# The first group's bias table split on chip, its row stores moved ahead, and one-bank units in attention B

## The chip, the cores and the metric

The kernel runs on all 8 cores of one Trainium2 chip. The cores don't talk to each other: each takes one of two batches and 256 of its 1024 tokens as queries of the last layer, and computes the first layer whole for its batch. The metric is the device time of the slowest core, in microseconds.

## What is computed

The reference is a chain of layers over `x` of shape (2, 1024, 128) with 16 heads of 8 features. Those that do work here are attention A with a relative bias, a layer norm on what the feed-forward step leaves, and a causal attention B, each with a residual sum:

```
x = x + attn_a(layernorm(x), Wq, bq, Wk, bk, Wv, bv, rel_emb)
x = x + ffn(layernorm(x))
x = x + attn_b(layernorm(x), in_proj, out_proj)
x = x + ffn(layernorm(x))

scores = einsum('bhid,bhjd->bhij', q, k) / sqrt(8)
bias   = rel_emb[:, clip(i - j + 255)]
attn_a = softmax(scores + bias) @ v
```

The kernel takes the saturated end of the bias off, so that it differs from zero only in the blocks near and above the diagonal: a table of 4 blocks of 128 by 128 for each head.

## The kernel before, in words

**Tiling.** Attention A is cut into 16 groups `n`: four query chunks `c` of 256 tokens by four groups `g` of 4 heads. `place_of` (line 89) orders them so that chunk 0 and 1 of group 0 come first (`n` 0 and 1), then chunk 0 and 1 of group 1 (`n` 2 and 3), of group 2 (`n` 4 and 5), and so on; only these eight use the bias table. Each `n` has 16 steps (a block of 128 keys by two halves of the heads): TensorE makes the scores into one of three ring banks (L697), adds the table in three bf16 parts where it applies (L714), ScalarE exponentiates (L969), TensorE weighs the values (L732). The maxima that the softmax takes off are made ahead from a second set of scores, 16 units `score` for each `n` (L662): VectorE reduces them (L1166), with the f32 table added where it applies (L1173). All matmul operands are bf16 in three parts, which sum to f32.

**Order.** `program()` (line 117) writes one list, `PROGRAM`, which every engine walks in order, doing its own share. The units `score` of group `n + 2` start in slot 6 of group `n`, so group 1's rows (`n` = 2) are first needed in the middle of `n` = 0, and group 2's (`n` = 4) in the middle of `n` = 2, at the 65th `score` unit (16 for each `n`). `AT_STEP` (line 77) gives the slots of the later layers' units.

**Rows.** For the matmuls, the parts of `q` and `k` must lie as rows in a new order over partitions. For group 0 this is done on chip (`akrows`, `aqrows`: L631, L644, by selection matmuls). For groups 1 to 3 SyncE stores the parts into HBM (`store_rows`, L458: six stores for each piece, each as soon as its part is made) and loads them back (`load_k` L465, `load_q` L473). TensorE waits for a group's four loads at its first `score` unit.

**Tables.** POOL makes the bias rows `rel_d` and their three bf16 parts `rel_p`. SyncE stores `rel_d`, ScalarE's queue stores `rel_p` (L891). `load_bias` (L481) reads the f32 table `hankel` (1 MB: each partition reads the row shifted by one), `load_bias_parts` (L490) the parts `hankel_p` (1.5 MB) in the same way. Both have two buffers, `g % 2`.

**SyncE's order before**, all in one queue: f32 table of group 0; wait for the `rel_p` stores; parts of group 0; row stores for group 1; loads of group 1's rows; f32 table of group 1; `k` and `q0` row stores of groups 2 and 3; later weights; then, in the loop, parts of group 1, the `q1` stores, the loads of group 2's rows and its f32 table.

**Start on the other engines.** ScalarE casts first parts (L931, L934), VectorE and POOL take them off (`remain`: L1146 on VectorE, L1372 on POOL, as `ON_POOL` says). POOL adds the value bias to `x` (L1503) right after the layer norm. When the first group's maxima are reduced (L1184), POOL splits them (L1390), TensorE transposes them and the first step starts.

**Banks.** Units take turns in four PSUM banks (`BANK`, line 238); a unit of two banks is aligned to an even one. In attention B, `yT` (normed tokens transposed, own tokens, own residual rows) and `kqv` (keys, queries and values) take two banks each. For the inner chunks POOL splits `kq_f` into parts (`split`, L1425) after `kqv` is moved; in the last chunk VectorE does (`cut_kq`, L1239), and ten warm-up matmuls (L851) run ahead of the query rows (L786).

Of the kernel before, what the change touches and what calls it, by code (L numbers as in the profile page):

```python
# [26 lines left out]
ALU = mybir.AluOpType  # L27
# [3 lines left out]
P = 128  # L31
# [4 lines left out]
E = 128  # L36
# [40 lines left out]
AT_STEP = {"ln_x": 7, "ln_keys": 9, "ln_done": 13, "yT": 17, "kqv": 19, "split": 19, "kstore": 23, "qrows": 27,  # L77
# [39 lines left out]
def program():  # L117
# [51 lines left out]
    out += [(what, c) for what in ("ln_x", "ln_keys", "ln_done", "yT", "kqv", "split")]  # L169
# [27 lines left out]
ON_POOL = (("remain", "k0", 1), ("remain", "k1", 0), ("remain", "k1", 1), ("remain", "q1", 0), ("remain", "q1", 1))  # L197
ON_SCALAR = ("maxima", "xT", "q", "v", "aqrows", "yT", "kqv", "qrows", "bscore", "bweigh", "battT")
# [3 lines left out]
def by_scalar(unit):  # L202

    if unit[0] == "krows":
        return unit[2] == 1
    if unit[0] == "akrows":
        return unit[1:] != (1, 0)
    if unit[0] == "keysT":
        return unit[1] == 0
    if unit[0] == "bT":  # L210
        return unit[1] < CH - 1 or unit[2] % 2 == 0
    return unit[0] in ON_SCALAR


def banks_of(unit):
# [3 lines left out]
    return 2 if unit[0] in ("yT", "kqv", "krows") else 1  # L219
# [6 lines left out]
for _u in PROGRAM:  # L226
# [3 lines left out]
    if _u[0] in ON_SCALAR + ON_VECTOR + ("keysT", "akrows", "krows", "bT"):  # L230
# [10 lines left out]
def layers(nc, x_in, wq, bq, wk, bk, wv, bv, rel, in_projT, out_projT, ln_g, ln_b, own_in, mask_in, out):  # L241
    with ExitStack() as ctx:
# [48 lines left out]
        row_max = sb("row_max", [P, 2, 2 * 2 * CB, 3])  # L291
        mx = sb("mx", [P, 8])
# [74 lines left out]
        hankel_loaded = [sem("hankel_loaded0"), sem("hankel_loaded1")]  # L367
        hankel_p_loaded = [sem("hankel_p_loaded0"), sem("hankel_p_loaded1")]
# [38 lines left out]
        def loads_of(g):  # L407

            return g // 2 + 1

# [14 lines left out]
        def _(sp):  # L425
# [50 lines left out]
            def load_bias(g):  # L476

                if g >= 2:

                    wait_taken(sp, score_units(2 * g - 3)[-1])  # L480
                sp.dma_start(hankel[g % 2][:, :, :, :],  # L481
# [54 lines left out]
            sp.wait_ge(rel_p_stored, 48)  # L536
            sp.wait_ge(lead_stored, 32)
            load_bias_parts(0)
            store_rows("q0_next", ("q0",), 1, 2, PIECES["q0"])
            store_rows("k_next", ("k0", "k1"), 1, 2, slice(0, T))  # L540
            load_k(1)
            load_q(1, "q0", rows_loaded[1])
            load_bias(1)
            store_rows("k", ("k0", "k1"), 2, GROUPS, slice(0, T))
            store_rows("q0", ("q0",), 2, GROUPS, PIECES["q0"])
            load_later_weights()
            for what, *args in PROGRAM:
                if what == "maxima":
# [3 lines left out]
                    if n == 1:  # L552
                        load_bias_parts(1)
# [18 lines left out]
        def _(pe):  # L572
# [132 lines left out]
            def add_far_bias(n, jb):  # L705
# [3 lines left out]
                if jb == NB - FAR + CB * c:  # L709
                    pe.wait_ge(hankel_p_loaded[g % 2], 16 * loads_of(g))  # L710
# [34 lines left out]
            def make_yT(unit):  # L745
# [6 lines left out]
                for i in range(CB):  # L752
# [3 lines left out]
                    last = nc.tensor.matmul(ps[OWN * i:OWN * (i + 1), HALF:HALF + E], own[:, :], x[:, t, :],  # L756
# [3 lines left out]
            def make_kqv(unit):  # L760
# [5 lines left out]
                nc.tensor.matmul(ps[:, W:W + QB], wB[:, 0, :], yT[:, W:W + QB], start=True, stop=True)  # L766
                for i in range(CB):
                    last = nc.tensor.matmul(ps[:, HALF + P * i:HALF + P * (i + 1)], yT[:, P * i:P * (i + 1)], wB[:, 2, :],
# [79 lines left out]
            def warm(times):  # L848

                for i in range(times):  # L850
# [7 lines left out]
                    "maxima": make_maxima, "turn": make_turn, "yT": make_yT, "kqv": make_kqv, "krows": make_rows,  # L858
# [13 lines left out]
        def _(act):  # L872
# [13 lines left out]

            def store_relative():

                act.wait_ge(rel_split, 2)
                for j in range(3):  # L890
                    act.dma_start(bass.AP(rel_p_rows.tensor, RPAD * j, [[3 * RPAD, H], [REL_COLS, REL // REL_COLS],  # L891
# [680 lines left out]
```

## Time and profile before

| | us |
|---|---|
| median of 3 runs | 354.18 (353.09 to 354.24) |
| the profiled execution, its own time | 354.32 |
| its span on the slowest core (core 3) | 352.4 |
| spans of all cores | 344.9 to 352.4 |
| TensorE matmuls busy | 298.9 (85% of the span) |
| VectorE busy | 240.8 (68%) |
| ScalarE busy | 217.3 (62%) |
| POOL busy | 74.5 (21%) |

The span runs from the first to the last instruction of a core; 1.9 us of the execution's time lie outside it. A busy share is an average over very different stages: the start (to about 36 us), the sixteen groups of attention A with attention B's inner chunks between their steps (to about 307 us), and the last chunk of B alone. A line such as `L662 PE MATMUL work<-k,q 51*128 51x512 bf16` is a matmul at line 662 that writes `work` from `k` and `q`. In the timeline the columns are start, duration, engine, line, operation, and how many were merged; in brackets, how long the engine stood idle before and what released it. `SPq` is SyncE issuing a DMA: the duration is that of the issue, not of the transfer.

### The profile page before, as it was taken

Reading aid. Unit: us, or ns where it says so; the run is one execution under the profiler, and the core shown is the slowest. Engines: PE = TensorE matmul, PEld = TensorE weight load, DVE = VectorE, ACT = ScalarE, POOL = GpSimd, SP = SyncE. Lnnn points to the kernel's source line nnn. Section 1 sums busy time; section 2 is a strip of 40 time slices with the busy share of each in tenths; the row PEclk is TensorE's granted clock in tenths of the full one; section 3 lists DMA queues with packets and bytes.
Section 4 is the critical chain, followed back from the end, with each engine's and each line's share of the span. In section 5 each row is a group of like instructions: output and inputs, shape, how many; then the busy total and the mean of one; then the engine's idle time right before and its main releaser. Section 6 shows DMA issues by size and latency. Waiting matters only on the chain.

```text
span 352.4 us, 8332 instructions; the slowest of 8 cores (344.9 to 352.4 us)
## 1 busy us (share of the span) xinstructions
PE 298.9 (85%) x3213; PEld 133.5 (38%) x3213; DVE 240.8 (68%) x597; ACT 217.3 (62%) x431; POOL 74.5 (21%) x171
## 2 busy tenths in 40 slices
PE   6796719989989989998888997898888789798982
PEld 2432203333333324333434442333433344245661
DVE  6568706688598688779795788889769422245772
ACT  4642503777477486575765996687758789601960
POOL 7522002074256110112423110103040100020000
PEclk9989555999999999999989999999999999999997
DMA  4556266855164200000030300000013000000000
GB/s 99 103 89 189 76 187 171 255 163 191 32 163 131 85 19 25 16 14 1 9 84 3 92 3 7 0 4 3 2 28 70 3 3 2 6 0 2 2 2 4
DMA packets 22408, 20.59 MB, mean 58 GB/s; under 512 B 2910, under 2 KB 19038, under 8 KB 22370
## 3 DMA queue, kind: packets, MB, share of 16 engines
q1 hardware_dynamic: 21986, 20.02, 21.3%
q8 instruction: 25, 0.41, 0.5%
q14 instruction: 13, 0.11, 0.1%
q10 hardware_dynamic: 384, 0.05, 0.1%
HBM read 15.82 MB, written 4.25 MB: 57 GB/s over the span
## 4 chain that ended last, share of the span: by engine, by line
PE 39%; DVE 23%; issue 15%; DMA 10%; ACT 6%; POOL 3%; SPq 3%; ACTq 0%; POOLq 0%; DVEq 0%
DVE row_max L1166 14%; PE work L732 10%; PE work L714 8%; PE work L697 6%; PE work L662 5%; DMA q<-q_rows 4%; DMA rel_p_rows<-rel_p 3%; ACT probs L969 2%; DVE work L1173 2%; SPq L458 2%; DVE minus_bmax L1268 2%; DMA k_rows<-parts 2%; PE work L814 2%; PE work L826 1%; DMA x<-in_L_attn_a_x 1%
## 5 line engine op out<-in xcount | busy, mean ns | idle before, releaser
L969 ACT ACTIVATE probs<-work 128x512 f32<-128x512 f32 x256 | 142.5, 601 | 62.4 <-PE work L697 30.6
L1166 DVE TENSOR_REDUCE row_max<-work 128x1 f32<-128x512 f32 (+2 forms) x240 | 142.0, 630 | 47.0 <-PE work L662 46.1
L662 PE MATMUL work<-k,q 51*128 51x512 bf16 x256 | 85.4, 402 | 11.8 <-DMA q<-q_rows 8.8
L732 PE MATMUL work<-probs,v_aug 128*9 128x256 f32 x1024 | 82.0, 390 | 3.4 <-ACT outT L976 2.9
L697 PE MATMUL work<-q,k 51*128 51x256 bf16 x512 | 82.7, 280 | 1.2 <-ACT q L943 0.7
L697 PEld LDWEIGHTS work<-q,k 51*128 51x128 bf16 x512 | 27.3, 96 | 66.0 <-ACT probs L969 34.7
L1268 DVE TENSOR_REDUCE minus_bmax<-work 128x1 f32<-128x256 f32 (+3 forms) x32 | 26.0, 817 | 17.0 <-PE work L805 12.6
L1173 DVE CUSTOM_DVE_ANT_1 work<-work,hankel 128x512 f32<-128x512 f32 (+2 forms) x48 | 26.7, 562 | 8.5 <-PE work L662 8.5
L714 PE MATMUL work<-hankel_p,ident_b 128*128 128x512 bf16 (+1 forms) x144 | 32.0, 361 | 0.0
L662 PEld LDWEIGHTS work<-k,q 51*128 51x128 bf16 x256 | 23.4, 95 | 21.6 <-issue 10.6
L1406 POOL TENSOR_TENSOR x<-x,att 128x64 f32<-128x64 f32 x15 | 4.8, 318 | 125.0 <-DVE att L1196 111.8
L732 PEld LDWEIGHTS work<-probs,v_aug 128*9 128x9 f32 x1024 | 16.3, 88 | 33.2 <-issue 22.0
L1360 POOL TENSOR_TENSOR rstd<-var_eps,minus_half 128x2 f32<-128x2 f32 (+2 forms) x14 | 10.4, 742 | 66.3 <-DVE var_eps L1096 55.7
L1030 ACT ACTIVATE xT<-work,minus_bmax 128x256 f32<-128x256 f32 (+3 forms) x16 | 12.7, 796 | 13.4 <-DVE minus_bmax L1268 13.4
L804 PE MATMUL work<-k2b,q2b 128*128 128x512 bf16 (+1 forms) x48 | 14.1, 349 | 5.0 <-ACT xT L1030 1.7
L714 PEld LDWEIGHTS work<-hankel_p,ident_b 128*128 128x128 bf16 x144 | 12.6, 101 | 14.3 <-issue 6.6
L1030 ACT ACTIVATE xT_keys<-work,minus_bmax 128x256 f32<-128x256 f32 (+3 forms) x16 | 12.8, 800 | 6.5 <-DVE minus_bmax L1268 6.2
L851 PE MATMUL work<-k2b 128*128 128x512 bf16 x54 | 14.5, 433 | 1.7 <-POOL k2b L1435 1.7
L814 PE MATMUL work<-ident,xT_keys 128*128 128x128 f32 x80 | 12.0, 280 | 2.2 <-ACT xT L1030 1.2
L814 PE MATMUL work<-ident,xT 128*128 128x128 f32 x80 | 12.0, 280 | 1.2 <-ACT xT L1030 0.8
L814 PEld LDWEIGHTS work<-ident,xT_keys 128*128 128x128 f32 x80 | 8.7, 141 | 5.3 <-ACT xT L1030 2.1
L814 PEld LDWEIGHTS work<-ident,xT 128*128 128x128 f32 x80 | 8.6, 141 | 4.4 <-ACT xT L1030 1.4
(159 smaller groups left out, 322.0 us busy)
## 6 DMA issues: line engine op xcount, KB each, us to landing
hankel_p<-rel_p_rows SPq DMA_DIRECT2D x4, 1536.0 KB, 9.2
hankel<-rel_f_rows SPq DMA_DIRECT2D x4, 1024.0 KB, 12.5
q<-q_rows SPq DMA_DIRECT2D x14, 102.0 KB
k<-k_rows SPq DMA_DIRECT2D x6, 204.0 KB
kb_rows<-kq_parts SPq DMA_DIRECT2D x18, 64.0 KB, 2.0
k2b<-kb_rows SPq DMA_DIRECT2D x6, 192.0 KB, 3.5
k_rows<-parts SPq DMA_DIRECT2D x6, 128.0 KB
q_rows<-parts SPq DMA_DIRECT2D x6, 128.0 KB, 5.8
```

What stands on the lines that cost most here:

```text
L662: end(nc.tensor.matmul(ps[:, :], q2[rows, 2 * g + h // 2, q0:q0 + P], k2[rows, 2 * g + h // 2, HALF * kh:HALF * (kh + 1)], start=True, sto ...
L697: last = nc.tensor.matmul(dst[:, p], k2[rows, 2 * g + p, P * jb:P * (jb + 1)], q2[rows, 2 * g + p, W * c:W * (c + 1)], start=(p == 0), sto ...
L714: last = nc.tensor.matmul(dst[:, :, 0:P * blocks], ident_b[:, :], hankel_p[g % 2][:, r:GH:2, part, P * first:P * (first + blocks)], start= ...
L732: last = nc.tensor.matmul(acc[32 * h:32 * h + VW, 0:W], v_aug[:, jb, GH * g + h, :], probs[at % BUFS][:, r, W * p:W * (p + 1)], start=(jb ...
L804: nc.tensor.matmul(ps[:, k0:k1], q2b[c % 2][:, p, :], k2b[:, p, k0:k1], start=True, stop=True)
L814: last = nc.tensor.transpose(ps[:, P * jb:P * (jb + 1)], probs_b[p % 2][:, P * jb:P * (jb + 1)], ident[:, :])
L851: nc.tensor.matmul(ring[i % RING][:, :], zeros[:, 0:P], zeros[:, 0:HALF], start=True, stop=True)
L969: nc.scalar.activation(probs[at % BUFS][:, r, :], ring[s % RING][:, :], ACT.Exp).then_inc(exp_made, 1)
L1030: nc.scalar.activation(probs_b[p % 2][:, 0:keys], ps_of(unit)[:, 0:keys], ACT.Exp, bias=minus_bmax[:, c % 2, p:p + 1]).then_inc(unit_moved, 1)
L1166: last = nc.vector.tensor_reduce(maxima[:, kh:kh + 1], ps[:, 0:near], AX.X, ALU.max)
L1173: last = nc.vector.tensor_tensor_reduce(out=far, in0=far, in1=bias, scale=1.0, scalar=LOWEST, op0=ALU.add, op1=ALU.max, accum_out=maxima[: ...
L1268: nc.vector.tensor_reduce(minus_bmax[:, c % 2, p:p + 1], ps_of(unit)[:, 0:W * (c + 1)], AX.X, ALU.max, negate=True).then_inc(bmax_made, 1)
```

## The change

- Group 0's parts `hankel_p` are no longer loaded. Once `hankel` of group 0 is there, ScalarE casts it (`tcast`, first part), POOL takes that off (`tremain`), ScalarE casts the rest (second part) and POOL takes that off (third part), each in two halves of two heads. New units in the list place them among the first group's scores.
- SyncE stores group 1's rows right after the load of the first f32 table, and issues the `rel_p` stores itself, behind group 1's f32 table; then it waits for them and loads the parts of group 1.
- The value bias is added by POOL behind the first maxima instead of at the start. The first remainder of `k1` moves from POOL to VectorE; the one `akrows` unit of VectorE moves to ScalarE.
- `yT` takes one bank; `kqv` becomes `kq` and `vb`, one bank each. The split of keys and queries waits for `kq` alone. In the last chunk VectorE alone reads `kq`.

```diff
-AT_STEP = {"ln_x": 7, "ln_keys": 9, "ln_done": 13, "yT": 17, "kqv": 19, "split": 19, "kstore": 23, "qrows": 27,
+AT_STEP = {"ln_x": 7, "ln_keys": 9, "ln_done": 13, "yT": 17, "kq": 19, "vb": 21, "split": 19, "kstore": 23, "qrows": 27,
...
-    out += [("remain", "q0", 1), ("v", 0), ("k", 1), ("akrows", 0, 0), ("cast", "k1", 0), ("aqrows", 0), ("akrows", 1, 0)]
-    out += [("remain", "k1", 0)] + first[:2] + [("cast", "k1", 1), ("remain", "k1", 1), ("aqrows", 1)] + first[2:5]
-    out += [("xT", 1)] + first[5:8] + [("akrows", 0, 1), ("akrows", 1, 1)] + first[8:10] + [("v", 1)] + first[10:13]
+    out += [("remain", "q0", 1), ("v", 0), ("k", 1), ("akrows", 0, 0), ("cast", "k1", 0), ("remain", "k1", 0)]
+    out += [("aqrows", 0), ("akrows", 1, 0)] + first[:2] + [("cast", "k1", 1), ("remain", "k1", 1), ("aqrows", 1)]
+    out += [("tcast", 0, 0), ("tcast", 0, 1), ("tremain", 0, 0), ("tremain", 0, 1)] + first[2:5] + [("xT", 1)] + first[5:8]
+    out += [("akrows", 0, 1), ("akrows", 1, 1), ("tcast", 1, 0)] + first[8:10] + [("v", 1), ("tcast", 1, 1)]
+    out += [("tremain", 1, 0), ("tremain", 1, 1)] + first[10:13]
...
-ON_POOL = (("remain", "k0", 1), ("remain", "k1", 0), ("remain", "k1", 1), ("remain", "q1", 0), ("remain", "q1", 1))
+ON_POOL = (("remain", "k0", 1), ("remain", "k1", 1), ("remain", "q1", 0), ("remain", "q1", 1))
...
-    return 2 if unit[0] in ("yT", "kqv", "krows") else 1
+    return 2 if unit[0] == "krows" else 1
...
             load_bias(0)
-            sp.wait_ge(rel_p_stored, 48)
-            sp.wait_ge(lead_stored, 32)
-            load_bias_parts(0)
             store_rows("q0_next", ("q0",), 1, 2, PIECES["q0"])
             store_rows("k_next", ("k0", "k1"), 1, 2, slice(0, T))
+            sp.wait_ge(lead_stored, 32)
             load_k(1)
             load_q(1, "q0", rows_loaded[1])
             load_bias(1)
+            sp.wait_ge(rel_split, 2)
+            for j in range(3):
+                sp.dma_start(bass.AP(rel_p_rows.tensor, RPAD * j, [[3 * RPAD, H], [REL_COLS, REL // REL_COLS], [1, REL_COLS]]),
+                             rel_p[:, j, :]).then_inc(rel_p_stored, 16)
+            sp.wait_ge(rel_p_stored, 48)
+            load_bias_parts(1)
             store_rows("k", ("k0", "k1"), 2, GROUPS, slice(0, T))
...
                     if n == 1:
-                        load_bias_parts(1)
                         store_rows("q1", ("q1",), 0, GROUPS, PIECES["q1"])
...
+                    if g == 0:
+                        pe.wait_ge(table_cast, 4)
+                        pe.wait_ge(table_left, 4)
...
+            def cast_table(part, i):
+                if part:
+                    act.wait_ge(table_left, i + 1)
+                    nc.scalar.activation(table_part(i, 1), table_rest[:, i], ACT.Copy).then_inc(table_cast, 1)
+                else:
+                    act.wait_ge(hankel_loaded[0], 16)
+                    nc.scalar.activation(table_part(i, 0), table_of(i), ACT.Copy).then_inc(table_cast, 1)
...
+            def remain_table(part, i):
+                pool.wait_ge(table_cast, 2 * part + i + 1)
+                if part:
+                    pool.wait_ge(table_left, i + 1)
+                whole, to = (table_rest[:, i], table_part(i, 2)) if part else (table_of(i), table_rest[:, i])
+                nc.gpsimd.tensor_tensor(to, whole, table_part(i, part), ALU.subtract).then_inc(table_left, 1)
...
-                wait_taken(pool, ("kqv", c))
+                wait_taken(pool, ("kq", c))
...
+                if n == 0:
+                    add_value_bias()
```

## Rows read from the trace of the kernel before

**Rows 1.** The page's slices, each 8.8 us: granted clock in tenths of full.

```profile
PEclk9989555999999999999989999999999999999997
```

**Rows 2.** Chain of waits, first 60 us: start, us, what.

```profile
11.27 10.77 DMA rel_p_rows<-rel_p
...
30.50 6.71 DMA k_rows<-parts
...
38.51 12.83 DMA q<-q_rows
```

**Rows 3.** Windows of core 3: length, then busy us of each engine, clock, DMA.

```profile
42.60:51.40 8.80, 0.07 (x1) 0.00 (x0) 1.26 (x4) 0.60 (x1) 0.00 (x0) 0.50 0.73 199
51.40:61.40 10.00, 9.93 (x51) 3.19 (x55) 6.26 (x16) 2.91 (x5) 2.33 (x6) 0.51 0.60 167
61.40:67.80 6.40, 6.40 (x58) 2.49 (x57) 2.80 (x6) 4.04 (x7) 0.00 (x0) 1.00 1.06 326
81.20:96.50 15.30, 14.84 (x144) 5.62 (x139) 11.19 (x32) 9.43 (x18) 4.38 (x19) 1.00 0.37 120
```

**Rows 4.** Timeline of the start, POOL, VectorE and ScalarE.

```profile
11.53 2.36 POOL L1503 TENSOR_TENSOR x<-x,bias_v 128x1024 f32<-128x1024 f32 x1 [1.54 <-ACT y L883]
...
12.88 1.55 DVE L1146 TENSOR_TENSOR rest<-qk_f,parts 128x512 f32<-128x512 f32 x1 [0.70 <-ACT parts L934]
...
14.95 0.67 DVE L1146 TENSOR_TENSOR rest<-qk_f,parts 128x512 f32<-128x512 f32 x1
...
21.60 1.15 POOL L1372 TENSOR_TENSOR parts<-rest,parts 128x512 bf16<-128x512 f32 x1 [0.74 <-ACT parts L931]
...
32.99 0.28 POOL L1390 TENSOR_SCALAR mx_wide<-mx 128x8 bf16<-128x8 f32 x1 [10.23 <-DVE mx L1184]
...
36.97 2.06 ACT L969 ACTIVATE probs<-work 128x512 f32<-128x512 f32 x4 [0.51 <-PE work L697]
```

**Rows 5.** Spans of the cores: us, mean granted clock; the second slowest.

```profile
core 1: 351.9 us, clock 0.953
```

**Rows 6.** Timeline of SyncE's queue, 39 to 72 us.

```profile
39.40 2.39 SPq L481 DMA_DIRECT2D hankel<-rel_f_rows  x1
...
50.36 3.76 SPq L458 DMA_DIRECT2D q_rows<-parts  x6
...
57.63 7.47 SPq L458 DMA_DIRECT2D q_rows<-parts  x6
65.15 1.06 SPq L465 DMA_DIRECT2D k<-k_rows  x2
...
69.06 2.51 SPq L481 DMA_DIRECT2D hankel<-rel_f_rows  x1
```

**Rows 7.** The page's DMA issues: count, KB each, us to landing.

```profile
kb_rows<-kq_parts SPq DMA_DIRECT2D x18, 64.0 KB, 2.0
```

**Rows 8.** Landing of the `hankel` loads issued at 10.7, 39.4 and 69.1 us.

```profile
DMA to landing us min/median/max: 10.7/10.7/10.7
...
DMA to landing us min/median/max: 14.5/14.5/14.5
...
DMA to landing us min/median/max: 12.3/12.3/12.3
```

**Rows 9.** Timeline of ScalarE: a copy of 1024 columns.

```profile
328.17 1.01 ACT L1004 ACTIVATE k2b<-work 128x1024 bf16<-128x1024 f32 x1
```

**Rows 10.** Line 662 up to its 65th matmul: core 3, then core 1.

```profile
L662 PE MATMUL work<-k,q x65: 372/387/631, 20.6 to 84.9; 51*128 51x512 bf16 x65
...
L662 PE MATMUL work<-k,q x65: 372/386/631, 19.3 to 81.3; 51*128 51x512 bf16 x65
```

**Rows 11.** TensorE's waits, 165 to 310 us: total, times, longest.

```profile
PE work L670 <- POOL mx_parts L1398: 1.6, 1, 1.6
...
PE work L765 <- DVE row_max L1166: 1.5, 2, 0.9
```

**Rows 12.** Timeline of TensorE in the last chunk: ten warm-up matmuls.

```profile
318.20 2.32 PE L851 MATMUL work<-k2b 128*128 128x512 bf16 x10
```

More of the change, by code:

```diff
@@ L168, in program @@
     out += [("turn", NG - 1)] + rest + [("warm", 30)]
-    out += [(what, c) for what in ("ln_x", "ln_keys", "ln_done", "yT", "kqv", "split")]
+    out += [(what, c) for what in ("ln_x", "ln_keys", "ln_done", "yT", "kq", "vb", "split")]
     out += [("warm", 10), ("qrows", c), ("krows", c, 0)]
@@ L205, in by_scalar @@
         return unit[2] == 1
-    if unit[0] == "akrows":
-        return unit[1:] != (1, 0)
+    if unit == ("kq", CH - 1):
+        return False
     if unit[0] == "keysT":
@@ L409, in loads_of, with table_of, table_part @@
             return g // 2 + 1
+        def table_of(i):
+            return hankel[0][:, 2 * i:2 * i + 2].rearrange("k h b q -> k h (b q)")
+        def table_part(i, part):
+            return hankel_p[0][:, 2 * i:2 * i + 2, part, :]
         def wait_probs_bT_free(engine, c, p):
@@ L755, in make_yT, with make_kq @@
                     nc.tensor.matmul(ps[:, W + OWN * i:W + OWN * (i + 1)], y[:, t, :], own[:, :], start=True, stop=True)
-                    last = nc.tensor.matmul(ps[OWN * i:OWN * (i + 1), HALF:HALF + E], own[:, :], x[:, t, :],
+                    last = nc.tensor.matmul(ps[OWN * i:OWN * (i + 1), W + QB:W + QB + E], own[:, :], x[:, t, :],
                                             start=True, stop=True)
                 end(last)
-            def make_kqv(unit):
+            def make_kq(unit):
                 c = unit[1]
@@ L765, in make_kqv, with make_vb @@
                 nc.tensor.matmul(ps[:, 0:W], wB[:, 1, :], yT[:, 0:W], start=True, stop=True)
-                nc.tensor.matmul(ps[:, W:W + QB], wB[:, 0, :], yT[:, W:W + QB], start=True, stop=True)
+                end(nc.tensor.matmul(ps[:, W:W + QB], wB[:, 0, :], yT[:, W:W + QB], start=True, stop=True))
+            def make_vb(unit):
+                ps = begin(unit)
                 for i in range(CB):
-                    last = nc.tensor.matmul(ps[:, HALF + P * i:HALF + P * (i + 1)], yT[:, P * i:P * (i + 1)], wB[:, 2, :],
+                    last = nc.tensor.matmul(ps[:, P * i:P * (i + 1)], yT[:, P * i:P * (i + 1)], wB[:, 2, :],
                                             start=True, stop=True)
@@ L885, in normalise @@
                 last.then_inc(y_by_scalar, 1)
[L887 to L891, printed above, removed]
-                                                                      [1, REL_COLS]]), rel_p[:, j, :])\
-                       .then_inc(rel_p_stored, 16)
             def move_keysT(unit):
@@ L984, in move_yT, with move_kq @@
                     act.wait_ge(stored, 16 * (c - 1))
[L985 to L987 removed]
+                nc.scalar.activation(x_own[c % 2][:, :], ps[0:QB, W + QB:W + QB + E], ACT.Copy).then_inc(unit_moved, 1)
+            def move_kq(unit):
                 c = unit[1]
[L989 removed]
                 wait_made(act, unit)
@@ L1331, in _ @@
                     max_b(item)
-                elif item in UNIT and not by_scalar(item):
-                    {"akrows": use_akrows, "keysT": use_keysT, "k": use_k, "score": use_score, "turn": use_turn,
+                elif item in UNIT and not by_scalar(item) and what != "kq":
+                    {"keysT": use_keysT, "k": use_k, "score": use_score, "turn": use_turn,
                      "krows": use_krows, "bT": use_bT, "bturn": use_bturn, "project": use_project}[what](item)
@@ L1511, in _ @@
                     later_constants(*args)
+                elif what == "tremain":
+                    remain_table(*args)
                 elif what == "turn":
```

50 lines of the change are left out of this document (24 added, 26 removed).

## The prediction

> **What bounds the kernel now.** I read the page's slices first, then the chain of waits, then the windows around the gap that it shows, and last the SyncE queue. In the slices the granted clock stands at half (1.2 of 2.4 GHz) in slices 4 to 6, about 35 to 61 us [rows 1]; elsewhere TensorE is dense. The chain of the first 60 us is almost all transfers [rows 2]: the three stores of `rel_p` (landed at 22.04 us), a line of row stores that SyncE could only issue behind that wait, their landing (37.21 us), and the loads of group 1's rows, which end at 51.34 us, 14.1 us after SyncE could issue the first of them. TensorE meets that load in order: from 42.6 to 51.4 us it is busy for 0.07 us of 8.8, and it then works 10 us at half clock before the clock comes back [rows 3]. A group of the same sixteen steps with the same bias table costs 15.3 us at full clock (81.2 to 96.5 us, same rows); the first group's run from the first exponential at 36.97 us [rows 4] to 67.8 us, 30.8 us. So 15.5 us are lost in the first group: 8.8 us of wait and about 6.7 us of clock. Only core 3 (352.4 us, the slowest) is told so far; core 1 is next with 351.9 us [rows 5].
>
> **The change, part by part.** The sum is made on core 3's profiled execution: 352.4 us of span, 354.32 us in all (1.9 us around it), 0.04% above the median of 354.18 us.
>
> *Rows ahead of the parts.* The 1.5 MB load of `hankel_p` for group 0 goes, and with it SyncE's wait for `rel_p`. The twelve row stores are then issued as their data come. The last waits for the second remainder of `k1` on POOL, which ends at 22.75 us [rows 4]; so it is issued by 23.4 us (a store takes about 0.6 us of issue, as six take 3.76 us [rows 6]). It lands after 2.0 us at the least (a 64 KB store alone [rows 7]) and 6.7 us at most (before, behind the big load [rows 2]): 25.4 to 30.1 us. I take 27.7, in the middle, since the stores still follow a 1 MB table load that lands at about 21.4 us [rows 8]. With the same 14.1 us, group 1's rows land at 41.8 us (39.5 to 44.2), against 42.6 us where TensorE reaches them. The wait of 8.8 us falls to 0 to 1.6 us, and TensorE stays busy, so the clock should come back earlier too.
>
> *Table parts on chip.* Added: four casts of 1024 columns on ScalarE and four subtractions of 1024 columns on POOL. ScalarE takes 1.01 us for 1024 columns [rows 9], so 4.0 us, placed where it waits for TensorE now. POOL takes 2.36 us for 1024 columns of two inputs and 1.15 us for 512 [rows 4], so 2.3 each, 9.2 in all. The first cast can start near 22.2 us, after the table landed; then POOL goes 23.3, 25.6, 28.2 (third cast, behind the half of `k` rows), 30.5 and is done at 32.8 us. POOL idles there now, 10.23 us until 32.99 us [rows 4], when the first maxima need it. The cover is just enough: 0 us taken; if the table lands 1 us later, or each step takes 2.9 us, group 0 starts up to 2.5 us later. The moved remainder of `k1` (0.67 us on VectorE against 1.15 on POOL [rows 4]) and the one unit of `k` rows that moves from VectorE to ScalarE roughly cancel on VectorE: 0. The value bias leaves the start; beside its 2.36 us a VectorE subtraction took 1.55 us instead of 0.67 [rows 4], so up to 0.9 us of the start is gained, which waits again for ScalarE and for the table: 0, with 0.9 as the other end. It now runs behind the first maxima, ahead of the `q1` remainder, which is needed some 8 us later.
>
> *What is late next.* `rel_p` is now stored by SyncE, behind the load of group 1's table, and SyncE waits for it before group 1's parts, the rows of groups 2 and 3, the weights and the `q1` rows. Before, that table was issued at 39.40 us and landed 14.5 us later [rows 6, 8], at 53.9 us: 16.7 us after the row stores. The small stores land about 0.6 us behind the table when they share the queues (22.04 against 21.4 us [rows 2, 8]); nearest rows, so 17.5 us behind 27.7: 45.2 us. The Trainium skill, DMA: Bandwidth & Descriptors, section on queues, rings and completion order, says that each DMA engine takes the descriptors of one issuer's ring in order and turns between the rings of different issuers; by it the move from ScalarE's ring to SyncE's speaks against the change, and the store cannot pass the table. From there SyncE issues the parts, six `k` stores that are held by them (as the `q1` stores were behind the same load: 7.47), `q0` (3.76), the weights and the parts (3.5, from the end of `q0` at 54.12 to 57.63), `q1` (3.8) [rows 6]: group 2's loads start at 63.8 us, against 65.15 now. The whole head start is used up there.
>
> Group 2's rows: loads from 65.15 us; the table behind them, issued at 69.06, landed after 12.3 us at 81.4 [rows 6, 8]. Group 1's rows landed 2.6 us ahead of their table (51.34 against 53.9), so group 2's are put at 78.8, 13.6 us after issue. TensorE's 65th score, the first of that group, ran at 84.9 us [rows 10]: 6.1 us of slack. After: 63.8 + 13.0 (a little less traffic ahead) = 76.8 us (73.5 to 79). TensorE would be there earlier: group 0 starts at 36.9 as before; seven steps to 42.6; nine more at full clock take 9/16 of 15.3, 8.6 us, at half clock 16.4 us (51.4 to 67.8, [rows 3], mixed); so group 0 ends at 52 to 59 us, and the 65th score comes 17.1 us after that (84.9 - 67.8): 69 to 76 us, some 71 to 74. **A new wait of 3 to 5 us** stands there, and the 65th score moves from 84.9 to 76.8: -8.1 us on core 3. After such a wait the clock may fall: 0 to +6.7 us (what it cost before); I take +1, since most of the next steps must find it low for that price. Core 1's 65th score ran at 81.3 us [rows 10]; its chain of stores is the same, so it gains 4.5 us.
>
> *B in one-bank units.* `kq` and `vb` take one bank each, and `kq` no longer waits for the values' two products. In the three inner chunks TensorE waited at these places 1.5 us for VectorE's banks and 1.6 us for the maxima behind POOL's split [rows 11]; 0 to 3.1 us, I take -1.0, as VectorE's own work stays. In the last chunk the cut starts 0.5 us earlier, but ten warm-up matmuls hold TensorE until 320.5 us [rows 12]: 0.
>
> **Sum.** Core 3: 352.4 - 8.1 + 1.0 - 1.0 = 344.3 us. Core 1: 351.9 - 4.5 + 1.0 - 1.0 = 347.4; its stretch after the 65th score is 270.6 us against core 3's 267.5, which needn't repeat in full, so 346.6. With 1.9 us around it: **348.5 us**.
>
> **The rivals.**
> *A: no new wait.* SyncE's stores are held less than before (six `k` stores take 3.8 us instead of 7.5 and the small stores land at once), group 2's rows come by 73 us, and the clock's 6.7 us are won as well. For: the loads ahead are fewer. Core 1's 65th score then comes at 73 us: 351.9 - 8.3 - 1 + 1.9 = 344.5 us. Chance 0.2.
> *B: the rows come only partly earlier.* The stores stay behind the table until 30 us or more, 1.5 to 3 us of wait remain, and POOL's steps delay the first maxima by 2.5 us; about 3 us gained: 351.2 us. Chance 0.12.
> *C, the other side: the small stores are slow.* Before, `rel_p` took 10.77 us to land [rows 2]. If they need that on top of the table's landing, SyncE goes on at 55.2 us, group 2's loads start at 73.8 and land at 86.8 us, later than 84.9. It decides from 8.1 us of extra landing on core 3, 4.5 on core 1. Core 1: 351.9 + 5.5 - 1 + 1.9 = 358.3 us with nothing for the clock. Against: they landed with the table before. Chance 0.06.
> *D: no net effect.* The wait only moves to group 2, and the clock falls there for as long as before: 354 us, chance 0.06.
>
> **How the numbers follow.** The forecast has 0.56 (346 to 351). The range 342.5 to 353 takes in A and B and leaves out C and D and a part of A's lower end. A difference of 0.3%, about what a measurement of this kernel can tell, is 1.1 us. Faster: forecast, A and B, 0.88; same: D, 0.06; slower: C, 0.06.
>
> **What would show it.** In the changed profile: no load of `hankel_p` before 40 us; group 1's rows landed by 42 us and no wait at them; POOL's four steps done by about 33 us; SyncE standing before the parts of group 1 until about 45 us; group 2's loads issued near 63.8 us, and a wait of 3 to 5 us on them at TensorE's 65th score near 77 us. The mechanism is wrong if that score finds its rows (then A), or if the first wait stays.

## The result, and the profile after

The changed kernel takes **345.01 us** (median of 4 runs, 343.53 to 348.71) against 354.21 for the kernel before on the same chip: ratio 0.9704, 95% interval 0.9663 to 0.9745, so 3% faster. The forecast was 348.5 us, range 342.5 to 353. Some executions of any of these kernels fall into a slower state; every ratio here, and every median in the experiments, is of the fast executions alone. The profiled execution took 344.61 us, with a span of 342.7 us on its slowest core. The cores, from the view of spans and clocks:

```profile
core 0: 336.7 us, clock 0.972
core 1: 340.4 us, clock 0.973
core 2: 340.0 us, clock 0.975
core 3: 335.8 us, clock 0.966
core 4: 338.7 us, clock 0.971
core 5: 335.0 us, clock 0.976
core 6: 337.0 us, clock 0.970
core 7: 342.7 us, clock 0.955
```

The cores lie 7.7 us apart, and the longest one sets the time. What makes three of them long is the question that the forecast did not settle. Four views of core 7 follow, each with its counterpart of before.

The granted clock in the page's 40 slices (against [rows 1]), 8.6 us each:

```profile
PEclk9988599995999999999999999999998999999997
```

Before, three slices stood at half. Now it is one and a part of the one ahead of it, near 32 to 42 us, and a second one, new, near 76 to 86 us.

SyncE's queue in the timeline (start, time in issue; against [rows 6]):

```profile
10.64 0.38 SPq L495 DMA_DIRECT2D hankel<-rel_f_rows  x1
13.33 3.88 SPq L470 DMA_DIRECT2D q_rows<-parts  x6
18.12 3.84 SPq L470 DMA_DIRECT2D k_rows<-parts  x6
24.44 0.76 SPq L477 DMA_DIRECT2D k<-k_rows  x2
26.59 2.52 SPq L495 DMA_DIRECT2D hankel<-rel_f_rows  x1
29.16 3.24 SPq L558 DMA_DIRECT2D rel_p_rows<-rel_p  x3
43.13 0.38 SPq L504 DMA_DIRECT2D hankel_p<-rel_p_rows  x1
43.61 6.01 SPq L470 DMA_DIRECT2D k_rows<-parts  x6
49.66 4.19 SPq L470 DMA_DIRECT2D q_rows<-parts  x6
...
56.93 4.80 SPq L470 DMA_DIRECT2D q_rows<-parts  x6
61.79 1.04 SPq L477 DMA_DIRECT2D k<-k_rows  x2
62.88 1.91 SPq L485 DMA_DIRECT2D q<-q_rows  x2
65.29 2.04 SPq L495 DMA_DIRECT2D hankel<-rel_f_rows  x1
```

No load of `hankel_p` stands ahead of 40 us. The row stores of group 1 go out as their data come, its loads start at 24.44 us (before, behind the stores' landing at 37.21 us [rows 2]), and no core waits for them. Then SyncE stands from 32.4 to 43.13 us: that is the wait for the `rel_p` stores, 10.7 us, behind group 1's f32 table. Everything for group 2 comes after it.

POOL's timeline of the start (against [rows 4]):

```profile
21.68 4.20 POOL L1401 TENSOR_TENSOR table_rest<-hankel,hankel_p 128x1024 f32<-128x1024 f32 x2 [0.82 <-ACT hankel_p L959]
27.19 4.21 POOL L1401 TENSOR_TENSOR hankel_p<-table_rest,hankel_p 128x1024 bf16<-128x1024 f32 x2 [1.31 <-ACT hankel_p L956]
31.85 0.28 POOL L1418 TENSOR_SCALAR mx_wide<-mx 128x8 bf16<-128x8 f32 x1 [0.45 <-DVE mx L1204]
33.34 2.34 POOL L1533 TENSOR_TENSOR x<-x,bias_v 128x1024 f32<-128x1024 f32 x1
```

The four subtractions take 2.1 us each and end at 31.4 us, 0.45 us before POOL gets the first maxima: the work on chip is covered.

What core 7 waits for at group 2 (engine, line, what it waited for: us in total, times, longest), first TensorE from 70 to 92 us, then the other engines from 65 to 95 us:

```profile
PE work L679 <- DMA q<-q_rows: 3.1, 1, 3.1
PE work L679 <- DVE row_max L1193: 0.3, 1, 0.3
```

```profile
POOL parts L1511 <- DMA q_rows<-parts: 4.2, 1, 4.2
DVE work L1193 <- DMA hankel<-rel_f_rows: 3.7, 1, 3.7
```

The chain of waits in that stretch (start, us, what), and windows of it (us, busy time and count of each engine, granted clock, DMA share, GB/s):

```profile
65.29 14.78 DMA hankel<-rel_f_rows
...
80.21 0.70 DVE work L1193
```

```profile
72.00:74.00 2.00, 0.00 (x0) 0.00 (x0) 0.39 (x3) 0.00 (x0) 1.28 (x7) 1.00 0.94 184
...
76.00:77.00 1.00, 1.00 (x7) 0.29 (x5) 0.52 (x1) 0.35 (x1) 0.78 (x4) 0.50 1.08 187
...
84.00:86.00 2.00, 2.00 (x15) 0.55 (x14) 0.15 (x1) 0.60 (x1) 0.00 (x0) 0.50 0.02 3
86.00:88.00 2.00, 2.00 (x17) 0.63 (x14) 1.26 (x4) 0.91 (x2) 0.00 (x0) 0.94 0.19 46
```

Two transfers are late here. TensorE waits 3.1 us for group 2's rows, until its 65th score runs at 74.82 us (before at 84.9 and 81.3 us [rows 10]). Then VectorE, which adds the f32 table to the far scores, waits 3.7 us for that table, which landed at 80.07 us. The chain names the table alone, but among TensorE's own waits on this core it hardly counts: TensorE was busy at half clock meanwhile and stood 0.3 us for it, until 81.02. What it lost besides is the clock: after the wait for the rows it is at half (0.50) from about 76 to 86 us. The group n = 2 takes 23.3 us, from the first of its exponentials to the first of n = 3, where an undisturbed one takes 15.2: 8.1 us lost, 3.4 by waits, and the other 4.7 I put down to the clock. No run parts clock and table on this core: at full clock TensorE would have come to the late table sooner. Other cores lose by the table: on core 1 of the second profile of this kernel (e6) TensorE's wait reads

```profile
PE work L679 <- DVE row_max L1193: 3.4, 1, 3.4
...
PE work L679 <- DMA q<-q_rows: 0.3, 1, 0.3
```

There the work banks fill behind VectorE, and TensorE stops for 3.4 us; n = 2 takes 20.8 us.

The length of a group can be taken on all cores. ScalarE's exponentials (L994 here) come 16 to a group, so the start of every sixteenth one marks a group. These are the means of the eight cores in us, worked out from the starts in each run's trace (the slowest core's span beside them):

| run | first exp. | n = 0 | n = 2 | n = 3 | n = 4 begins | from there to the end | span, mean | slowest |
|---|---|---|---|---|---|---|---|---|
| before | 36.1 | 27.2 | 15.2 | 13.7 | 105.7 | 243.0 | 348.7 | 352.4 |
| after | 35.9 | 19.3 | 18.0 | 14.0 | 100.5 | 237.8 | 338.3 | 342.7 |
| e1 two banks | 35.5 | 20.4 | 18.4 | 13.8 | 101.5 | 242.7 | 344.2 | 346.4 |
| e2 table alone | 36.2 | 22.5 | 16.0 | 14.2 | 102.3 | 238.2 | 340.5 | 344.1 |
| e3 order alone | 35.9 | 24.4 | 17.1 | 14.7 | 105.6 | 243.0 | 348.6 | 353.1 |
| e4 rel_p early | 35.6 | 20.2 | 16.5 | 14.2 | 99.9 | 238.3 | 338.1 | 340.5 |
| e5 rows 2, 3 first | 35.5 | 19.9 | 16.6 | 14.7 | 100.1 | 238.4 | 338.6 | 342.0 |
| e6 after, again | 35.3 | 20.5 | 17.9 | 13.8 | 101.0 | 237.7 | 338.7 | 341.2 |
| e7 group 2 first | 35.8 | 19.9 | 23.8 | 13.2 | 106.1 | 237.7 | 343.8 | 346.0 |
| e8 yT in one bank | 35.3 | 19.5 | 18.5 | 13.8 | 100.6 | 241.1 | 341.7 | 345.6 |
| e9 and zero late | 35.0 | 19.9 | 15.5 | 16.4 | 100.3 | 239.1 | 339.4 | 341.6 |
| e10 value bias first | 36.1 | 19.6 | 19.3 | 14.1 | 102.6 | 237.8 | 340.4 | 343.5 |
| e11 and maxima on chip | 35.6 | 19.7 | 15.5 | 13.4 | 97.7 | 237.4 | 335.0 | 336.9 |
| e12 maxima alone | 35.9 | 19.2 | 18.3 | 13.4 | 100.3 | 237.4 | 337.7 | 340.9 |

(n = 1 takes 13.4 us in all of them.) So on the mean core the change gave 10.4 us: 7.9 in the first group, 3.1 lost again at n = 2 and 3, and 5.2 behind n = 4, where only B's units were touched. That last number is the surprise.

### The profile page after: what moved, and what is told of

Same layout as the page of the kernel before. It is cut to its first block, busy times and chain, and to the rows that moved or that the text cites. A ratio compares the mean times of both kernels' runs of the same rounds, so it can differ in the third digit from the quotient of the medians.

```text
span 342.7 us, 8340 instructions; the slowest of 8 cores (335.0 to 342.7 us)
## 1 busy us (share of the span) xinstructions
PE 299.9 (88%) x3213; PEld 133.0 (39%) x3213; DVE 240.2 (70%) x597; ACT 221.2 (65%) x436; POOL 81.4 (24%) x174
## 4 chain that ended last, share of the span: by engine, by line
PE 40%; DVE 26%; issue 15%; ACT 7%; DMA 6%; POOL 5%; POOLq 0%; SPq 0%; ACTq 0%; DVEq 0%
DVE row_max L1186 14%; PE work L753 10%; PE work L735 7%; PE work L714 6%; PE work L679 5%; DMA hankel<-rel_f_rows 4%; DVE work L1193 3%; ACT probs L994 2%; PE work L838 2%; DVE minus_bmax L1288 2%; DVE stats L1113 1%; PE work L850 1%; PE work L828 1%; DMA x<-in_L_attn_a_x 1%; PE work L648 1%
## 5 line engine op out<-in xcount | busy, mean ns | idle before, releaser
L994 ACT ACTIVATE probs<-work 128x512 f32<-128x512 f32 x256 | 142.4, 601 | 57.4 <-PE work L735 31.4
L714 PE MATMUL work<-q,k 51*128 51x256 bf16 x512 | 83.7, 281 | 0.7 <-ACT q L968 0.7
L753 PEld LDWEIGHTS work<-probs,v_aug 128*9 128x9 f32 x1024 | 16.3, 88 | 32.8 <-issue 21.0
L1380 POOL TENSOR_TENSOR rstd<-var_eps,minus_half 128x2 f32<-128x2 f32 (+2 forms) x14 | 10.4, 745 | 66.8 <-DVE var_eps L1123 55.4
```

The lines of the kernel that those rows point to most:

```text
L714: last = nc.tensor.matmul(dst[:, p], k2[rows, 2 * g + p, P * jb:P * (jb + 1)], q2[rows, 2 * g + p, W * c:W * (c + 1)], start=(p == 0), sto ...
L753: last = nc.tensor.matmul(acc[32 * h:32 * h + VW, 0:W], v_aug[:, jb, GH * g + h, :], probs[at % BUFS][:, r, W * p:W * (p + 1)], start=(jb ...
L994: nc.scalar.activation(probs[at % BUFS][:, r, :], ring[s % RING][:, :], ACT.Exp).then_inc(exp_made, 1)
```

## The experiments

Ratios are to the kernel before, run on the same chip, with 95% intervals. The changed kernel was run a second time (e6) with 0.9742 (0.9686 to 0.9797).

**e1: B's units back to two banks.** yT and kqv take two banks each again, and one last matmul serves both.

```
-    return 2 if unit[0] == "krows" else 1
+    return 2 if unit[0] in ("yT", "kqv", "krows") else 1
...
+                nc.tensor.matmul(ps[:, W:W + QB], wB[:, 0, :], yT[:, W:W + QB], start=True, stop=True)
+                for i in range(CB):
+                    last = nc.tensor.matmul(ps[:, HALF + P * i:HALF + P * (i + 1)], yT[:, P * i:P * (i + 1)], wB[:, 2, :],
+                                            start=True, stop=True)
```

> The changed kernel with B's units as before (yT and kqv of two banks each, one last matmul for both); start and loads as changed. Forecast's step: 1.0 us slower than the changed kernel (345.0 us), so 346.0 us, with up to 3.1 us (348.1 us); the waits of TensorE for VectorE and POOL at the units of B in the three inner chunks come back to some 3 us in sum. Rival, the units are worth nothing: 344.5 to 345.5 us.

Measured 350.59 us, ratio 0.9856 (0.9778 to 0.9934). From n = 4 to the end the mean core takes 242.7 us, as before the change (243.0), where the changed kernel takes 237.8: the units are worth **4.9 us**, beyond the 3.1 us that the forecast held possible. The windows of a stretch with such units show where. Core 3 of the kernel before, then core 7 of the changed kernel, from the tenth group's first exponential to the next, and from the fourteenth's:

```profile
183.47:203.65 20.18, 17.44 (x206) 8.48 (x207) 13.77 (x28) 15.11 (x36) 3.83 (x10) 1.00 0.18 42
251.83:269.72 17.89, 15.77 (x230) 8.01 (x228) 12.14 (x28) 11.91 (x28) 4.44 (x11) 1.00 0.11 27
```

```profile
177.02:195.17 18.15, 17.56 (x206) 8.51 (x207) 14.12 (x28) 14.93 (x36) 3.83 (x10) 1.00 0.21 49
243.35:259.12 15.77, 15.38 (x230) 8.01 (x228) 11.56 (x27) 11.91 (x29) 4.45 (x11) 1.00 0.12 30
```

TensorE does the same work in both (17.44 and 17.56 us, 206 matmuls). What goes is its idle time: 2.74 to 0.59 us, and 2.12 to 0.39 us. Much of it stood at the units themselves. The view of [rows 11] has a third row there, at `yT`, which the forecast did not count; before it is 1.0 to 1.6 us on the eight cores, on core 3 (L754), and then on core 7 after (L775):

```profile
PE work L754 <- DVE row_max L1166: 1.3, 1, 1.3
```

```profile
PE work L775 <- DVE row_max L1186: 0.3, 1, 0.3
```

No row names `kq` or `vb` on that core, and the wait for the maxima behind POOL's split is 1.2 us instead of 1.6. So the three rows fall from 4.4 to 1.5 us. The other 2.0 of the 4.9 us are spread over smaller rows, and no run says what ties them to the banks.

**e8: only yT in one bank**, kqv as before in two. Edit against e1:

```
-    return 2 if unit[0] in ("yT", "kqv", "krows") else 1
+    return 2 if unit[0] in ("kqv", "krows") else 1
```

> The changed kernel with kqv as before (two banks, one unit) but yT in one bank. From the first exponential of n = 4 to the end the changed kernel takes 237.8 us (mean of the cores), with both units of two banks 242.7. Theory (a unit of two banks waits until half of the four banks are free, so each of the two costs about half): 239.5 to 241 us. Rival 1, the kqv unit is all of it: 242 to 243 us. Rival 2, yT is all of it: 237.5 to 238.5 us.

From n = 4 on 241.1 us, in one run: of the 4.9 us, 1.6 are yT's and 3.3 come with kqv's split (its banks, the later values and POOL's earlier start, which no run parts). TensorE's wait at `yT`, 0.8 to 1.6 us on the cores of e1, is 0.3 us or gone here. Neither unit is all of it; the theory's equal halves were not met either.

**e2: the table on chip, the order of before.**

```
             load_bias(0)
+            sp.wait_ge(rel_p_stored, 48)
             store_rows("q0_next", ("q0",), 1, 2, PIECES["q0"])
...
-            sp.wait_ge(rel_split, 2)
-            for j in range(3):
-                sp.dma_start(bass.AP(rel_p_rows.tensor, RPAD * j, [[3 * RPAD, H], [REL_COLS, REL // REL_COLS], [1, REL_COLS]]),
-                             rel_p[:, j, :]).then_inc(rel_p_stored, 16)
-            sp.wait_ge(rel_p_stored, 48)
-            load_bias_parts(1)
...
                     if n == 1:
+                        load_bias_parts(1)
                         store_rows("q1", ("q1",), 0, GROUPS, PIECES["q1"])
...
+                    if item[0] == "ln_in_late":
+                        store_relative()
```

> The changed kernel with the queue's order of before: rel_p stored from ScalarE's queue, SyncE waits for it ahead of the row stores, group 1's parts loaded behind the first maxima of n = 1; the table of group 0 still made on chip, so no 1.5 MB load. Theory (order and table each give a part): the wait for rel_p ends near 22 us, the row stores land near 32 instead of 37 us, group 1's rows near 46 us, so TensorE waits 3 to 6 us there: 348 to 351 us. Rival 1, the load alone was the cost: 344 to 346 us. Rival 2, the order is all: 353 to 355 us.

Measured 344.63 us, ratio 0.9691 (0.9617 to 0.9764), not to be told from the whole change. The wait at group 1's rows is back, but only 0.2 to 3.6 us on seven cores, and n = 0 takes 22.5 us on the mean core instead of 19.3 and 20.5. In return n = 2 takes 16.0 us instead of 18: TensorE comes there later, and SyncE asks for group 2 about as early. Order and stores as changed gain 1.8 to 2.2 us on the mean core (340.5 against 338.3 and 338.7), and on the slowest, which counts, 1.4 and 2.9 us in single profiles, nothing that the times resolve. By the time rival 1 holds: the load was most of the cost. In the first group of the mean core, the table alone gives 4.7 of the 7.9 us.

**e3: the order alone.** In the kernel before, the rows go ahead and `hankel_p` of group 0 is still loaded.

```
             load_bias(0)
-            sp.wait_ge(rel_p_stored, 48)
-            load_bias_parts(0)
             store_rows("q0_next", ("q0",), 1, 2, PIECES["q0"])
             store_rows("k_next", ("k0", "k1"), 1, 2, slice(0, T))
             load_k(1)
             load_q(1, "q0", rows_loaded[1])
+            sp.wait_ge(rel_p_stored, 48)
+            load_bias_parts(0)
             load_bias(1)
```

> The kernel before with the row stores of group 1 and its row loads ahead of the wait for rel_p; group 0's parts are still loaded (1.5 MB), ahead of group 1's f32 table. Theory (the order needs the table on chip): rows of group 1 land near 43 us, but the f32 table of group 1, behind the parts, lands near 53 us where VectorE wants it at 43 to 45 us, so a wait of 7 to 10 us of VectorE stands in the place of TensorE's: 351 to 355 us. Rival (the order is all): 345 to 347 us.

Measured 353.67 us, ratio 0.9931 (0.9894 to 0.9968): the order needs the table. The waits from 33 to 60 us on core 2 of this kernel:

```profile
DVE work L1173 <- DMA hankel<-rel_f_rows: 4.7, 1, 4.7
...
PE work L714 <- DMA hankel_p<-rel_p_rows: 2.8, 1, 2.8
...
PE work L662 <- DMA q<-q_rows: 0.9, 1, 0.9
```

The rows come, and now the two tables are late; VectorE's waits are shorter (up to 4.9 us) than the 7 to 10 us expected, and the time is as expected.

**e4: rel_p stored early**, directly behind group 0's f32 table, so that SyncE finds it landed later.

```
             load_bias(0)
+            sp.wait_ge(rel_split, 2)
+            for j in range(3):
+                sp.dma_start(bass.AP(rel_p_rows.tensor, RPAD * j, [[3 * RPAD, H], [REL_COLS, REL // REL_COLS], [1, REL_COLS]]),
+                             rel_p[:, j, :]).then_inc(rel_p_stored, 16)
             store_rows("q0_next", ("q0",), 1, 2, PIECES["q0"])
```

> The changed kernel with its three rel_p stores issued by SyncE directly behind group 0's f32 table (near 12 us) instead of behind group 1's. Theory (what is left on the slow cores is group 2's rows and table, late because SyncE stands at rel_p until 43 us): SyncE issues the k stores near 32 us instead of 43.6, group 2's loads near 52 us instead of 61.8, its f32 table lands by 72 us instead of 80; no wait at the 65th score and none of VectorE for that table on any core; the group n = 2 takes 15 to 16.5 us on every core (now 20.3, 21.7 and 23.3 us on cores 1, 2 and 7). The slowest core comes to 336 to 338.5 us of span: 338 to 340.5 us. Rival 1 (the spread of the cores has another source): 344 to 346 us. Rival 2 (three more stores ahead of the row stores delay these, and the wait at group 1's rows comes back by 1 to 3 us): 345 to 349 us.

Measured 344.98 us, ratio 0.9681 (0.9607 to 0.9754): no gain that can be told, where 338 to 340.5 was expected, and VectorE's waits for group 2's f32 table remain (3.8 and 4.5 us on two cores, 0.2 and 0.7 on two others). None of its cores waits for group 2's rows, and n = 2 still takes 19.7 and 20.4 us on those two cores: the late table alone is enough for that. VectorE now also waits for group 1's table, 2.2 us on two cores. SyncE's queue on core 7 of this kernel:

```profile
30.78 0.66 SPq L504 DMA_DIRECT2D hankel_p<-rel_p_rows  x1
31.54 16.06 SPq L470 DMA_DIRECT2D k_rows<-parts  x6
47.65 3.87 SPq L470 DMA_DIRECT2D q_rows<-parts  x6
```

The semaphore wait is gone, and the six `k` stores then take 16.06 us to issue (13.6 to 16.1 us on the eight cores), where the six of `q` take 3.87. In front of them in the queue stand two tables, 1 MB and 1.5 MB, which landed at 46.4 and 50.7 us. SyncE is on at 47.65 us instead of 49.66. The wait for the semaphore was not the limit: without it SyncE is held by the transfers in front.

**e5: the stores for groups 2 and 3 ahead of rel_p**, and **e6: the changed kernel again** beside it. Edit of e5:

```
             load_bias(1)
+            store_rows("k", ("k0", "k1"), 2, GROUPS, slice(0, T))
+            store_rows("q0", ("q0",), 2, GROUPS, PIECES["q0"])
             sp.wait_ge(rel_split, 2)
```

> The changed kernel with SyncE's row stores for groups 2 and 3 (six of k, six of q0) ahead of its rel_p stores and of the wait for them; nothing else is moved. Theory (SyncE's place in its queue decides when group 2's f32 table starts): the twelve stores go out at 29 to 37 us while SyncE stood before, group 2's loads start near 57 us instead of 55 to 62, its f32 table is issued by 60 us and lands by 74 us; VectorE's wait for it falls to 0 to 2 us on every core (now up to 3.7 us): 341 to 344 us. Rival (the queue is full whatever the order, as the early rel_p stores showed, where six k stores took 14 to 16 us to issue): 344.5 to 345.5 us.

> The changed kernel itself, as the measure for the two beside it: 344 to 346 us; VectorE waits 2 to 4 us for group 2's f32 table on two to four of the cores, not always the same.

e5: 343.82 us, ratio 0.9682 (0.964 to 0.9725); e6: 344.81 us, 0.9742 (0.9686 to 0.9797). The intervals overlap, so a gain of 0.6% is possible and not shown. The theory's finer claim fell: VectorE still waits for group 2's table on six cores, up to 4.1 us. On the worst of them (core 1) that load is issued at 62.13 us, still behind the `q1` stores. In e6 VectorE waits for that table on cores 1, 2, 3, 4 and 6, in the first profile on 1, 2, 4 and 7: the cores change from run to run.

**e7: group 2's loads ahead of the q1 stores**, on top of e5.

```
                     if n in (1, 3):
                         load_k(n // 2 + 2)
                         load_q(n // 2 + 2, "q0", rows_loaded[n // 2 + 2])
                         load_bias(n // 2 + 2)
+                    if n == 1:
+                        store_rows("q1", ("q1",), 0, GROUPS, PIECES["q1"])
```

> As the run with the stores of groups 2 and 3 ahead of rel_p, and besides, at n = 1 SyncE loads group 2's rows and f32 table ahead of the q1 row stores (not needed before n = 4). Theory: group 2's loads start near 49 us and its f32 table is issued near 53 us, lands by 68 us, ahead of its first use at 73 to 76 us: no wait for it on any core, the group n = 2 takes 15.2 to 16 us on all cores, slowest span 337 to 339 us: 339 to 341 us. Rival 1 (the spread of the slow cores has another source): 344.5 to 345.5 us. Rival 2 (q1 stores now late hold POOL at n = 2 and with it the maxima of n = 3): one core or more waits for maxima there, 343 to 347 us.

Measured 349.29 us, ratio 0.9835 (0.9794 to 0.9877), against 344.81 and 0.9742 for the changed kernel beside it: slower by 0.9% in the ratios, with intervals that just touch. No core waits for group 2's rows or table any more; rival 2 came, and cost more than its 343 to 347 us. Waits of core 3 of this kernel from 60 to 95 us:

```profile
POOL parts L1511 <- DMA q_rows<-parts: 14.2, 1, 14.2
...
PE work L687 <- POOL mx_parts L1426: 9.8, 1, 9.8
```

POOL zeroes the parts of q and k behind the maxima of n = 2 and must wait for every row store first. The maxima of n = 3 stand behind that on POOL, and TensorE behind them.

**e9: the zeroing one group later**, on top of e7.

```
                 elif n == 2:
-                    for name in rows_stored:
-                        pool.wait_ge(rows_stored[name], 16 * SLOTS)
-                    for m in parts_all:
-                        then_own(nc.gpsimd.memset(m[:, :, :], 0.0))
                     for m in q2b:
                         then_own(nc.gpsimd.memset(m[:, :, :], 0.0))
                 elif n == 3:
+                    for name in rows_stored:
+                        pool.wait_ge(rows_stored[name], 16 * SLOTS)
+                    for m in parts_all:
+                        then_own(nc.gpsimd.memset(m[:, :, :], 0.0))
```

> As the run with group 2's rows and f32 table ahead of the q1 row stores, and besides POOL zeroes the parts of q and k (which must wait for every row store) behind the maxima of n = 3 instead of those of n = 2. Theory (that run was slow by POOL's wait of 8 to 14 us for the q1 stores alone, ahead of the maxima of n = 3): no such wait, no wait for group 2's rows or table on any core, the group n = 2 takes 15.2 to 16.5 us everywhere (23.8 there, 17 to 18 in the changed kernel, means of the cores); slowest span 336 to 339 us: 338 to 341 us, ratio to the kernel before 0.955 to 0.965. Rival (what the cores lose there comes back at the next transfers, group 3's rows and table or q1's): 343 to 346 us.

n = 2 falls to 15.5 us, as the theory had it, and the time stays that of the changed kernel: 344.05 us, ratio 0.9673 (0.9627 to 0.972). The rival holds: n = 3 takes 16.4 us, and n = 4 too is longer (16.7 against 15.2, mean). Core 5 of this kernel, waits from 84 to 118 us:

```profile
PE work L714 <- DMA q<-m_rows: 4.7, 1, 4.7
```

From n = 3 on the maxima go to q's rows through SyncE's queue. The 6 KB store of n = 4 was issued at 90.39 us there and its load could follow at 97.34 only, behind group 3's rows and f32 table, which landed at 97.2.

**e11: the maxima of n = 3 and 4 on chip**, on top of e9, and **e12: that alone** on the changed kernel.

```
-ON_CHIP = 3
+ON_CHIP = 5
```

> As the run before with POOL's zeroing behind the maxima of n = 3, and besides the maxima of n = 3 and n = 4 are placed in q's rows on chip, as those of n = 0 to 2 are, and not through SyncE's queue. Theory (the time won at group 2 came back as TensorE's wait of 2.4 to 4.7 us for the maxima of n = 4, whose 6 KB store landed 7 us after its issue, behind group 3's f32 table): no wait for maxima at n = 3 and 4, the groups n = 3 and 4 take 13.2 to 14.5 and 15.2 to 15.5 us (16.4 and 16.7 there, means of the cores), the mean of the spans falls from 339.4 to 336 to 337 us, the slowest to 338 to 340: 340 to 342 us, ratio to the kernel before 0.955 to 0.963. Rival (the wait moves on to n = 5 or 6, or four more matmuls and a move of ScalarE cost as much): 343.5 to 345.5 us.

> The changed kernel with the maxima of n = 3 and n = 4 placed on chip and nothing else. Theory (in the changed kernel group 2's rows and table decide, and the maxima have slack): 344 to 346.5 us, VectorE's waits of 2 to 4 us for group 2's table stay on two to four cores. Rival (the maxima through the queue already cost as much there): 341 to 343 us.

e11: **339.25 us, ratio 0.9528 (0.9473 to 0.9582)**, faster than both kernels and a little better than the 340 to 342 us expected; the interval does not touch either of the changed kernel's two. Its longest and its shortest core:

```profile
core 0: 336.9 us, clock 0.970
...
core 6: 332.9 us, clock 0.985
```

n = 2 takes 15.5 to 15.8 us on every core, n = 3 13.4; two cores still wait 0.9 and 1.5 us for group 2's table. The cores lie 4.0 us apart instead of 7.7 (5.4 in e6). e12: 343.36 us, ratio 0.9661 (0.9603 to 0.9719); VectorE's waits for group 2's table stay on five cores (up to 4.0 us), so the maxima alone cannot be told from the changed kernel. The time lies between its theory (344 to 346.5 us) and its rival (341 to 343). Neither e9 nor e12 has the gain of e11; it needs the moves together. Whether it needs each part of e9 was not tried.

**e10: the value bias back at the start.**

```
                     nc.gpsimd.memset(v_aug[:, :, :, DH:VW], 1.0).then_inc(ident_made, 1)
+                    add_value_bias()
```

> The changed kernel with the value bias back at the start, ahead of the remainders of q and k on POOL. Forecast's step: nothing, the first exponential stays at 35.3 to 35.9 us (mean of the cores of the changed kernel's two profiles). Rival (beside it VectorE's subtraction slows by 0.9 us, and POOL's remainder and so the table parts come later): the first exponential 0.9 to 2 us later. The time within 344 to 347 us.

The first exponential comes at 36.1 us on the mean core against 35.9 and 35.3; time 345.49 us in one run. The two differ by 0.2 and 0.7 us, which is inside the forecast's ends; other kernels with the start of the changed one lie further apart (35.0 to 35.9 us in e5 to e9, e11 and e12), so the move's worth is not settled.

## Why the prediction was right or wrong

*The start: right, in mechanism and nearly in size.* Forecast: rows landed by 41.8 us, no wait or 1.6 us, SyncE at the loads by 27.7 (measured 24.44). The wait is gone on all cores, and e3 and e2 show that it was the 1.5 MB load and not the order that mattered most: order alone gained 0.7% in all, and left out of the change it costs 2.0 to 3.2 us of the first group's 7.9. The forecast gave both edits one term and did not part them.

*The table on chip: right.* POOL done at 31.4 us (forecast 32.8), nothing taken; the first exponential did not move (36.1 and 35.9 us).

*What is late next: the place right, the rows earlier, the table behind them missed.* SyncE goes on at 43.13 us (forecast 45.2): the stores were issued by 32.4 us, and the wait for them ended 0.4 us after the table in front of them had landed, at 42.7. The Trainium skill, DMA: Bandwidth & Descriptors, section on queues, rings and completion order, says that a DMA engine takes one ring's descriptors in order. The trace here agrees, but is no test of it: before, the same stores went through ScalarE's queue and also landed 0.6 us behind a table (22.04 against 21.4 us [rows 2, 8]). Group 2's loads start at 61.79 us (forecast 63.8). The 65th score runs at 71.8 to 74.8 us (forecast 76.8), and only three cores wait for its rows (3.1, 3.7 and 1.3 us). The step that failed is the one behind it: "After such a wait the clock may fall: 0 to +6.7 us (what it cost before); I take +1". On core 7 some 4.7 us went there. And the forecast followed the rows alone and did not ask for the f32 table that is loaded behind them, though it had that table's landing in its rows [rows 6, 8], and VectorE needs it within 2 us of the 65th score (74.8 and 76.5 us on core 7). On cores without a wait for the rows the table stops TensorE instead (e6, and e4 where it alone is left). From the 65th score to the end core 7 takes 267.8 us, cores 3, 5 and 6, which waited for neither, 262.7 to 263.6: table and clock cost the slowest core 4 to 5 us beyond the wait for the rows.

*B's units: mis-sized.* -1.0 us forecast with -3.1 as the far end; -4.9 measured (e1). The term added two waits, 1.5 us at kqv and 1.6 us for the maxima [rows 11], and took a third of them. Kqv's split gave 3.3 us, about their sum. `yT`'s own wait of 1.3 us, in the same view, was put at nothing without a reason, and yT gave 1.6 (e8). A safer far end was TensorE's whole idle time in those stretches, 4.9 us by the windows.

*The sum.* The forecast's slowest core had its 65th score at 76.8 us and 269.8 us behind it, 346.6 of span. Measured were 74.8 and 267.8, 342.7 with the rounding. The score came 2.0 us earlier; behind it B gave 3.9 us more than the forecast held, and clock and table took back 1.9 of that, as the remainder. So the forecast was 3.5 us too long, inside its range, with two terms wrong in opposite directions: that it came so near is in part luck. Rival A's time, 344.5 us, was nearer, but its mechanism, no new wait at the rows, holds on five of the eight cores and not on the slowest. B, C and D fell.

*What stays open.* Why the same load lands on one core after 12 and on another after 16 us, and on other cores in the next run, no run here tells. Why the first group still takes 18 to 22 us with hardly any wait was not tried either. A part of the clock's loss never belonged to the wait for the rows. Ahead of that wait on core 3 before, and at the same place on core 7 after:

```profile
34.20:42.60 8.40, 7.28 (x44) 2.15 (x44) 5.97 (x20) 4.33 (x8) 1.35 (x2) 0.50 0.17 49
```

```profile
35.80:43.80 8.00, 7.74 (x54) 2.10 (x49) 7.50 (x22) 4.75 (x9) 1.54 (x2) 0.62 0.37 55
```

After the change the clock falls at 31 to 34 us on every core, about where TensorE waits 2.2 us for the first maxima, and stays at half for 7 to 17 us. So the 6.7 us of clock that the prediction counted behind the wait for the rows were not all its price.

## What to carry to other kernels

Where one queue issues every transfer, taking a load out of it can help more than reordering it: here each new order behind the change (e4, e5, e7, e9) mostly chose which consumer waited, until the last small transfers with a near deadline were taken off the queue too (e11). When a wait is removed, list every transfer of the next stage with its own consumer and deadline, above all the one behind the obvious one. And price a change of buffers by the waits at every unit that it changes, with the engine's idle time in the whole stretch as the far end.

## What the runs showed of the hardware that was not expected

- SyncE, which waited for no semaphore, could still be held at the issue: six stores behind a 1 MB and a 1.5 MB load in flight took 16.06 us to issue (e4, core 7), against 3.87 us for the next six.
- A store of 6 KB took up to 7 us from its issue until the load behind it could go (90.39 to 97.34 us, e9, core 5), behind the rows and the f32 table of a group.
- Behind a wait of 3.1 us of TensorE the granted clock stood at half instead of full (1.2 and 2.4 GHz) for 10.2 us, with TensorE busy for 9.7 of 10 us; the group took 4.7 us more than its waits (core 7 of the changed kernel). At a wait of 3.7 us (core 2 there) it was 6.8 us, at one of 3.4 us (core 1 of e6) 3.4 us.
